# Adjacency of one unit in eleven by a two-bank VectorE addition instead of TensorE transposes

## The edit

Unit 5 of each head is handled apart. TensorE makes both of its logit tiles without transposes, and one VectorE addition over both banks adds the transposed adjacency of both tiles. The other four odd units stay as they were. The transposed adjacency table gets a slot more (18 instead of 17), the natural one a slot less (4 instead of 5); the transposed tile that this needs is now also stored to memory in layer 0, and a block's tables come by 16 loads instead of 17.

```diff
+        BOTH = 5
...
         def seed_at(u):
 
-            return 3 * (u // 2)
+            return 3 * (u // 2) + (1 if u > BOTH else 0)
 
         def add_at(u):
 
-            return 3 * (u // 2) + 2
+            return seed_at(u) + 2
+
+        def natural_at(u):
+
+            return u // 2 - (1 if u > BOTH else 0)
...
         def kept_turned(c):
 
-            return c % 4 != 2 or c >= 20
+            return c % 4 != 2 or c >= 20 or c // 2 == BOTH
...
                 if u == 5:
                     pe.sem_inc(exp_done[1 - s.j], -UNITS)
+                if u == BOTH:
+                    logit(s, u, 0, True).then_inc(logits, 1)
+                    logit(s, u, 1, True).then_inc(plain, 1)
+                    return
                 logit(s, u, 1, True).then_inc(plain, 1)
                 r = s.kind.rt
                 for t in range(s.kind.nt):
-                    pe.matmul(psS[:, pair(s.j, u), t * r:(t + 1) * r], adj_natural[0:r, t, u // 2, :], ident[0:r, 0:r],
+                    pe.matmul(psS[:, pair(s.j, u), t * r:(t + 1) * r], adj_natural[0:r, t, natural_at(u), :], ident[0:r, 0:r],
                               start=(t == 0), stop=False, is_transpose=True, skip_group_check=True)
                 logit(s, u, 0, False).then_inc(logits, 1)
...
             def add(s, u, turn):
                 bank, w = pair(s.j, u) + 1, s.kind.w
                 dve.wait_ge(plain, 5 * turn + u // 2 + 1)
+                if u == BOTH:
+                    dve.tensor_tensor(psS[:, bank - 1:bank + 1, 0:w], psS[:, bank - 1:bank + 1, 0:w],
+                                      adj_turned[:, add_at(u):add_at(u) + 2, 0:w], ALU.add).then_inc(added, 1)
+                    return
                 dve.tensor_tensor(psS[:, bank, 0:w], psS[:, bank, 0:w], adj_turned[:, add_at(u), 0:w], ALU.add)\
                     .then_inc(added, 1)
```

More of the change, by code:

```diff
@@ L136, in program @@
         hn = work[:, 2 * NPAD:3 * NPAD].rearrange("p (t f) -> p t f", f=P)
-        SIZES = [("rows", BT * N), ("turned", 17 * BW), ("natural", BT * 5 * P), ("probs", UNITS * 1024),
+        SIZES = [("rows", BT * N), ("turned", 18 * BW), ("natural", BT * 4 * P), ("probs", UNITS * 1024),
                  ("junk", 4 * CW), ("k_max", N), ("k_exp", NPAD), ("q_max", BW), ("q_exp", BW),
@@ L146, in program @@
         adj_rows = spot["rows"].rearrange("p (t n) -> p t n", t=BT)
-        adj_turned = spot["turned"].rearrange("p (c n) -> p c n", c=17)
-        adj_natural = spot["natural"].rearrange("p (t e m) -> p t e m", t=BT, e=5)
+        adj_turned = spot["turned"].rearrange("p (c n) -> p c n", c=18)
+        adj_natural = spot["natural"].rearrange("p (t e m) -> p t e m", t=BT, e=4)
         probs = spot["probs"].rearrange("p (u c n) -> p u c n", u=UNITS, c=2)
@@ L264, in program @@
         CLEARED = 15
-        TABLES = 17
+        TABLES = 16
+        BOTH = 5
         def block_number(kind, b):
@@ L481, in load_tables @@
                 kind = first.kind
[L482 to L485, removed]
-                                     .rearrange("(c p) n -> p c n", p=P)).then_inc(tables_in, 16)
[L487 to L491, removed]
-                                     .rearrange("(t p) m -> p t m", p=kind.rt)).then_inc(tables_in, 16)
[L493 to L497, removed]
@@ new lines, in load_tables @@
+                for u in range(UNITS):
+                    at, c = seed_at(u) if is_seeded(u) else add_at(u), 2 * u
+                    if u == UNITS - 1:
+                        sp.dma_start(adj_turned[:, at, 0:kind.w], adj_t[c * P:(c + 1) * P, bass.ds(first.n0, kind.w)])\
+                            .then_inc(tables_in, 16)
+                        sp.dma_start(adj_turned[0:TAIL, at + 1, 0:kind.w], adj_t[(c + 1) * P:N, bass.ds(first.n0, kind.w)])\
+                            .then_inc(tables_in, 16)
+                    elif is_seeded(u) or u == BOTH:
+                        sp.dma_start(adj_turned[:, at:at + 2, 0:kind.w],
+                                     adj_t[c * P:(c + 2) * P, bass.ds(first.n0, kind.w)]
+                                     .rearrange("(c p) n -> p c n", p=P)).then_inc(tables_in, 16)
+                    else:
+                        sp.dma_start(adj_turned[:, at, 0:kind.w],
+                                     adj_t[(c + 1) * P:(c + 2) * P, bass.ds(first.n0, kind.w)]).then_inc(tables_in, 16)
+                        sp.dma_start(adj_natural[0:kind.rt, 0:kind.nt, natural_at(u), :],
+                                     adj[bass.ds(first.n0, kind.w), c * P:(c + 1) * P]
+                                     .rearrange("(t p) m -> p t m", p=kind.rt)).then_inc(tables_in, 16)
@@ L1053, in _ @@
             cleared_parts = clear(spot["v_pad"], 0.0)
-            cleared_parts = clear(adj_turned[:, 16, :], 0.0)
+            cleared_parts = clear(adj_turned[:, 17, :], 0.0)
             cleared_parts = clear(part_max[:, :, :, :], 0.0)
```

## What the kernel has to compute

```python
scale = d ** (-0.5)
q = (x @ Wq.T).reshape(d, n, h)
k = (x @ Wk.T).reshape(d, n, h)
v = (x @ Wv.T).reshape(d, n, h)
a = jnp.einsum('dnh,dmh->dnm', q, k) * scale
a = a + spatial_encoding + edge_encoding      # both are adj
a = jax.nn.softmax(a, axis=2)
out = jnp.einsum('dnm,dmh->dnh', a, v)
```

## Where the time went without the edit

| what | value |
|---|---|
| time, median of 3 runs | 14709.44 us |
| lowest and highest of them | 14699.11 us, 15670.22 us |
| the profiled execution's own time | 14633.03 us |
| its span | 14631.2 us |
| PE busy | 13722.9 us (94%) |
| DVE busy | 12735.7 us (87%) |
| ACT busy | 12383.8 us (85%) |
| adjacency transposes in units (L789) | 14080, 2135.5 us |
| additions in units (L1261) | 3840, 2425.8 us |
| mean granted clock of TensorE | 0.967 |

### Profiler output for the unedited kernel

One profiled execution on the slowest core, in us unless ns is written; L12 is line 12 of the kernel. 1 busy time (PEld: TensorE's weight loads), 2 busy tenths in 40 slices (PEclk: granted clock), 3 DMA queues, 4 the chain that ended last, 5 costly groups with the idle time before them and its releaser, 6 DMA issues. The chain is left out here.

```text
span 14631.2 us, 289243 instructions
## 1 busy us (share of the span) xinstructions
PE 13722.9 (94%) x87962; PEld 5845.9 (40%) x87962; DVE 12735.7 (87%) x39829; ACT 12383.8 (85%) x14309; POOL 931.7 (6%) x4629
## 2 busy tenths in 40 slices
PE   5779999999999999999999999999999999999987
PEld 3323333333333333333333333333344444444445
DVE  3779999998999998999999899999879998899975
ACT  1469999998999998999999899999879997899971
POOL 0000000000000000000000000000000000000000
PEclk8889999999999999999999999999989999899987
DMA  6363333332222223222222322222223333233345
GB/s 248 96 155 63 65 62 65 63 65 82 60 59 58 60 58 85 58 60 59 59 60 58 85 58 59 60 58 60 66 73 78 76 78 87 67 77 77 77 107 169
DMA packets 1347747, 1137.92 MB, mean 78 GB/s; under 512 B 875197, under 2 KB 1180245, under 8 KB 1336806
## 3 DMA queue, kind: packets, MB, share of 16 engines
q1 hardware_dynamic: 1347638, 1136.60, 30.6%
HBM read 1011.68 MB, written 135.90 MB: 78 GB/s over the span
## 5 line engine op out<-in xcount | busy, mean ns | idle before, releaser
L1244 DVE CUSTOM_DVE_ANT_0 arena<-psP,arena 128x452 f32<-128x452 f32 (+3 forms) x16896 | 9968.3, 621 | 1205.1 <-PE psP L762 1044.2
L993 ACT ACTIVATE arena<-psS 128x1024 f32<-128x1024 f32 (+1 forms) x8448 | 7649.8, 915 | 1020.3 <-PE psS L767 777.5
L762 PE MATMUL psP<-arena 72*128 72x452 bf16 (+1 forms) x16893 | 5559.3, 364 | 299.8 <-DVE part_max L1244 286.4
L767 PE MATMUL psS<-arena 75*128 75x512 bf16 (+1 forms) x16896 | 5309.4, 358 | 154.6 <-ACT psS L971 91.8
L971 ACT ACTIVATE psS<-arena 128x1024 f32<-128x1024 f32 (+1 forms) x4608 | 4272.2, 927 | 295.8 <-DMA arena<-adj_t 149.7
L799 PE MATMUL psO<-arena 128*32 128x512 f32 (+4 forms) x36864 | 4202.9, 528 | 0.2 <-ACT arena L993 0.2
L762 PEld LDWEIGHTS psP<-arena 72*128 72x128 bf16 (+1 forms) x16893 | 1753.6, 106 | 4536.9 <-DVE part_max L1244 3409.9
L1261 DVE TENSOR_TENSOR psS<-psS,arena 128x512 f32<-128x512 f32 (+1 forms) x3840 | 2425.8, 632 | 99.8 <-PE psS L767 99.5
L767 PEld LDWEIGHTS psS<-arena 75*128 75x128 bf16 x16896 | 1650.5, 100 | 1246.9 <-ACT psS L971 496.1
L789 PE MATMUL psS<-ident,arena 128*128 128x128 f32 (+1 forms) x14080 | 2135.5, 270 | 0.0
L789 PEld LDWEIGHTS psS<-ident,arena 128*128 128x128 f32 (+1 forms) x14080 | 1793.5, 142 | 479.4 <-issue 16.1
(11 more groups left out here) (113 smaller groups left out, 2784.6 us busy)
## 6 DMA issues: line engine op xcount, KB each, us to landing
arena<-k_parts SPq DMA_DIRECT2D x1536, 380.8 KB
arena<-in_adj SPq DMA_DIRECT2D x30, 2708.0 KB, 12.4
arena<-q_parts SPq DMA_DIRECT2D x3072, 24.0 KB
arena<-v_tiles SPq DMA_DIRECT2D x768, 88.0 KB, 3.0
arena<-in_adj SPq DMA_DIRECT2D x39, 1354.0 KB, 8.6
arena<-att_out SPq DMA_DIRECT2D x84, 576.0 KB, 7.3
att_out<-arena SPq DMA_DIRECT2D x2048, 18.0 KB
arena<-q_parts SPq DMA_DIRECT2D x1536, 15.5 KB
```

The costliest lines, as they stand in the source:

```text
L762: pe.matmul(psP[0:r, c % 3, 0:w], q_max[s.j][0:KQ, t * P:t * P + r], k_max[s.j][0:KQ, cc * CW:cc * CW + w], start=True, stop=True).then_in ...
L767: return pe.matmul(psS[:, pair(s.j, u) + x, 0:kind.w].rearrange("p (t n) -> p t n", t=kind.nt), k_exp[s.j][0:KQ + 3, c * P:(c + 1) * P], q ...
L993: act.activation(probs[:, u, :, 0:w], psS[:, slot:slot + 2, 0:w], ACT.Exp, scale=2.0)\
L1244: dve.tensor_tensor_reduce(junk[0:r, c % 3, 0:w], psP[0:r, c % 3, 0:w], adj_rows[0:r, t, cc * CW:cc * CW + w], 1.0, LOWEST, ALU.add, ALU.m ...
```

## Expected

All three engines were taken as nearly full in the attention, TensorE fullest. Its relief of some 310 us, less a wait in the wide steps, left 128 plus 85 us, about 210 us: 14500 us, range 14390 to 14720 us.

## On the chip

The kernel now needs 0.82% more time.

| | before | after |
|---|---|---|
| median, range of the executions | 15046.64 us of 4 (14699.11 to 15670.22) | 14837.95 us of 4 (14800.06 to 15795.75) |
| executions that the ratio uses | 14709.44, 14699.11 us | 14829.53, 14800.06, 14846.38 us |
| ratio to before | | 1.0082, 95% interval 1.0044 to 1.0121 |

The kernel became slower, by 0.8%. In some executions of either kernel the granted clock is lower for long stretches; the ratio leaves them out, and as the profiled execution of the changed kernel is one of them (15795.75 us, clock 0.895), only stretches at clock 1.00 are read from it here.

What follows compares the result with a forecast made beforehand.

Steps and rivals of the forecast that it cites:

- VectorE's idle time: Attention steps: VectorE's 1.5 us idle per wide and 1.2 us per narrow step can hold the second bank, leaving about 1 us.
- Transposes out of TensorE: Four transposes fewer per wide step give TensorE back 0.44 us, narrow steps about 0.33 us; some 310 us in all.
- The second bank's duration: Unit 5's addition: at 1.04 ns a column, the second bank costs VectorE 0.53 us wide, 0.34 us narrow.
- The exponent of unit 5 waits for the long addition: Unit 5, wide steps: this wait loses part of the gain, leaving 0.25 us a step; the narrow gain is kept.
- The other side: Slower case: long addition delays unit 5's exponent and the score banks' release, idling TensorE; 0.3 us a step net, 14940 us.
- the other case: Faster case: 0.25 us a wide step left and the narrow gain kept, 128 plus 85 us, about 210 us in all.

## Looking back

### Why the prediction was wrong

The forecast was 14500 us, 210 us faster. Measured were 14800 to 14846 us, 0.8% slower.

- **Main cause.** VectorE's second bank costs a wide step its full duration. With the transposes gone and the addition kept at one bank (one tile's adjacency left out), a step took 18.44 us; with both banks added it took 18.97 us, 0.53 us more, while the second bank lasts 538 ns. The longer addition delays the release of the score banks. TensorE's program has a score ahead of the logits of unit 6, that score waits 0.38 us for a bank, and ScalarE waits for the logits; the logits of unit 7 are held in the same way. When one score was moved behind the logits of each of these units, with the same long addition, the step fell to 18.70 us, and the kernel took 14618 to 14692 us, 1.0006 of before. This order was not tried in the kernel before, so not all of that gain need be the loss undone. The wide steps make 152 of the 209 us that the steps account for; the narrow ones lose their time in part in another wait, told below.
- **The step that failed: VectorE's idle time, 1.5 us a wide and 1.2 us a narrow step, would hold the second bank.** An average of idle time was taken for slack at the place. VectorE's longest wait in a wide step, 0.65 us, lies at its end. Between the addition of unit 5 and the logits of unit 7 the kernel before had one wait of 0.23 us. An unused 452-column addition of 619 ns put in there, with all transposes kept, cost a wide step 0.225 us and made the kernel 1.0102 times as long; 0.39 us of it were held. With the transposes gone none of the 538 ns was.
- **Transposes out of TensorE, 0.44 us a wide step.** The size was right: the score behind the values goes out 0.45 us sooner. Its worth was not. Without the VectorE cost a wide step gained 0.236 us: the wait of 0.34 us ahead of the exponent of unit 6 went, and the one ahead of unit 8 grew from 0.24 to 0.42 us. In narrow steps the gain was 0.04 us, not the 0.33 us of the forecast. That TensorE was 98% busy there didn't mean that its time set the pace.
- **The second bank's duration, 0.53 us.** Right: 538 ns.
- **The exponent of unit 5 waits for the long addition.** The forecast named this as the place of the loss, in the wide steps alone, with 0.19 us of the gain lost there. In a wide step it starts 0.13 us later, but with the unused 452-column addition a wide step took 18.90 us whether it was put ahead of unit 5's signal to ScalarE or behind it: the wait takes the place of the one that follows. In the narrow steps, where the forecast had no such wait, ScalarE waits 0.42 us for the long addition in each step. It starts that exponent 1.90 us behind that of unit 4 instead of 1.56 us. The narrow steps lose 0.22 us; the unused addition, of 330 columns there, cost them 0.26 us. How their loss divides between this wait and the 0.18 us that a score waits there for its bank was not tested.
- **The other side.** The forecast did name the release of the score banks together with the exponent of unit 5, as a way to 14940 us. The mechanism was there; at 0.297 us a wide and 0.221 us a narrow step it makes 209 us, about the size stated, but the sum was built on the other case, and the range of 14390 to 14720 us left it out.

In numbers for one wide step: without the transposes -0.236 us, and with the second bank added to that kernel +0.533 us, which leaves +0.297 us. For one narrow step: -0.04 and +0.26, which leaves +0.22 us.

### What to carry to other kernels

Before work is moved to an engine with idle time, look in the timeline where that idle time lies: what counts is the slack between the place of the new work and the next buffer or signal that another engine waits for. In a kernel whose engines pass buffers round in a ring, ask what stands in the other engine's queue behind the instruction that waits for this buffer; here the logits stood behind a score, and a change of one expression in the order brought a wide step from 18.97 to 18.70 us, against 18.675 us before the change. The two sides of a move don't add up. The relief alone gave 0.236 us a wide step, and 619 ns of VectorE time alone, with the transposes kept, cost 0.225 us, which together would come to about nothing; the relief made VectorE's time dear, and the step lost 0.297 us. So price the cost in the kernel that already has the relief.

### What the runs showed of the hardware

- An addition of two fp32 operands, one in PSUM, took 505, 695, 848 and 1233 ns for 330, 512, 660 and 1024 columns: one addition over two banks of 512 took 157 ns less than two over one bank each.
- In the narrow blocks TensorE's granted clock fell to 0.50, its 1.2 GHz level, for long stretches of some executions. In the changed kernel's trace it fell where TensorE stood idle in part at the change to the second narrow block: it was 1.00 until 13120 us, with TensorE busy 9.8 of 10 us, then 0.80 while TensorE was busy for 3.8 of 10 us, then 0.50. It had come back to 1.00 near 12300 us after 0.50 with TensorE busy all the time for over 1000 us. Two narrow stretches of the changed kernel:

```profile
10900.00:11200.00 300.00, 300.00 (x1312) 127.49 (x1312) 182.22 (x563) 166.60 (x237) 15.89 (x78) 0.50 0.18 44
12400.00:12700.00 300.00, 291.57 (x2227) 133.18 (x2230) 283.24 (x958) 268.03 (x401) 26.63 (x132) 1.00 0.31 77
```

At 0.50 TensorE is busy all the time and ScalarE does 237 instructions in 300 us instead of 401. The execution that these rows are from has a mean clock of 0.895 and took 15796 us, some 970 us more than those at 0.965 to 0.969; the kernel before took 15730 us at 0.888 and 14606 to 14688 us at 0.963 to 0.969. This is several times what the change does. Why it comes in some executions was not looked into.
